# Attention rounds reordered: scores, both transposes, values; three transpose banks, one value bank

**Trace summary.** How to read it: one execution, slowest core, us unless ns; L and a number is a source line. 1 busy time by engine, 2 the same in 40 slices (tenths; PEclk the granted TensorE clock), 3 DMA queues, 4 the chain that set the end, 5 groups by cost and what they waited for, 6 DMA issues and landing times. The chain is left out here.

```text
span 2274.5 us, 40041 instructions
## 1 busy us (share of the span) xinstructions
PE 2144.8 (94%) x14945; PEld 1560.3 (69%) x14945; DVE 1747.3 (77%) x2722; ACT 1406.5 (62%) x2482; POOL 1093.6 (48%) x1367
## 2 busy tenths in 40 slices
PE   2899998899996899999999999999999999999988
PEld 2777776677774666666666666666666666666667
DVE  8877666308884888888888888888888888888655
ACT  2234343102333778887887888788788878878643
POOL 0000000404442666676667667666666766676500
PEclk7699999899997899999999999999999999999999
DMA  3000002803444122121222112121221212211255
GB/s 97 19 1 1 1 0 54 187 24 139 177 185 159 45 69 67 58 68 61 71 65 64 62 62 64 60 76 56 67 67 58 69 60 71 66 58 53 80 186 189
DMA packets 118252, 171.54 MB, mean 75 GB/s; under 512 B 34096, under 2 KB 44720, under 8 KB 117936
## 3 DMA queue, kind: packets, MB, share of 16 engines
q1 hardware_dynamic: 109360, 152.26, 22.0%
q10 hardware_dynamic: 8704, 16.78, 1.9%
HBM read 111.25 MB, written 57.74 MB: 74 GB/s over the span
## 5 line engine op out<-in xcount | busy, mean ns | idle before, releaser
L1221 DVE TENSOR_REDUCE nmax<-ps 128x1 f32<-128x1024 f32 x512 | 623.3, 1217 | 62.9 <-PE ps L1108 59.9
L1171 ACT ACTIVATE pt<-ps 128x512 f32<-128x512 f32 x768 | 461.1, 601 | 224.6 <-PE ps L1116 224.6
L1163 ACT ACTIVATE prob<-ps,nmax 128x1024 f32<-128x1024 f32 x512 | 571.2, 1116 | 10.1 <-DVE wl L1224 9.8
L1116 PEld LDWEIGHTS ps<-ident_sb,prob 128*128 128x128 f32 x4096 | 439.6, 141 | 194.5 <-issue 155.7
L1116 PE MATMUL ps<-ident_sb,prob 128*128 128x128 f32 x4096 | 561.5, 280 | 3.7 <-ACT pt L1171 3.7
L1132 PE MATMUL ps<-pt,v_all 128*64 128x256 f32 x4096 | 498.3, 385 | 0.9 <-DVE pt L1245 0.9
L1108 PE MATMUL ps<-k_hi,qa 64*128 64x512 f32 x2048 | 395.7, 423 | 22.1 <-POOL k_lo L1316 14.1
L1132 PEld LDWEIGHTS ps<-pt,v_all 128*64 128x64 f32 x4096 | 271.8, 136 | 154.3 <-issue 42.5
L797 POOL TENSOR_TENSOR rope_ab<-rope_tu 128x1024 f32<-128x1024 f32 x40 | 95.6, 2391 | 512.4 <-DVE rope_tu L892 512.4
L1245 DVE COPY pt<-ps 128x512 f32<-128x512 f32 x256 | 177.1, 692 | 163.8 <-PE ps L1116 163.7
L1303 POOL TENSOR_TENSOR prob<-prob,wl 128x192 f32<-128x192 f32 (+1 forms) x512 | 278.1, 574 | 10.0
(11 more groups left out here) (144 smaller groups left out, 2994.9 us busy)
## 6 DMA issues: line engine op xcount, KB each, us to landing
qf<-q_scr SPq DMA_DIRECT2D x256, 128.0 KB, 2.8
q_scr<-rope_ab SPq DMA_DIRECT2D x32, 512.0 KB, 3.1
c_scr<-c_st ACTq DMA_DIRECT2D x32, 512.0 KB, 2.7
c_sb<-c_scr SPq DMA_DIRECT2D x64, 256.0 KB, 2.8
r_sb<-r_scr SPq DMA_DIRECT2D x128, 128.0 KB, 2.9
o_scr<-o_t SPq DMA_DIRECT2D x64, 256.0 KB, 2.0
o<-o_scr SPq DMA_DIRECT2D x64, 256.0 KB, 3.0
k_scr<-rope_ab SPq DMA_DIRECT2D x8, 512.0 KB, 3.5
```

The lines of the kernel that those rows point to most:

```text
L1116: ins = pe.transpose(ps[:, 4 + half, (cc % 4) * P:(cc % 4 + 1) * P], prob[:, v % NU, cc * P:(cc + 1) * P], ident[:])
L1163: act.activation(prob[:, u % NU], ps[:, s0:s0 + 2, :].rearrange("p a n -> p (a n)"), ACT.Exp, bias=nmax[:, u % NU:u % NU + 1], accum_out=s ...
L1171: act.activation(pt_view(v, half), t_view(half), ACT.Copy).then_inc(t_free[half], 1)
L1221: dve.tensor_reduce(nmax[:, u % NU:u % NU + 1], src, X, ALU.max, negate=True).then_inc(max_done, 1)
```

**Starting point.**

| what | value |
| --- | --- |
| median of three runs | 2271.37 us |
| profiled execution, its own time | 2276.28 us |
| span of its trace | 2274.5 us |
| granted TensorE clock, whole span | 0.967 of full speed |
| stretch 1300 to 1700 us: TensorE busy, granted clock | 400.00 of 400 us, 1.00 |
| same stretch: VectorE, ScalarE, GpSimd busy | 342.19, 323.29, 274.73 us |
| rounds of two units in the attention phase | 256 |

**Reference program.**

```python
# B=2, T=1024, H=32 heads, HKV=8, D=64; all float32
q = apply_rope((x @ W_q).reshape(B, T, H, D), freqs)
k = apply_rope((x @ W_k).reshape(B, T, HKV, D), freqs)
v = (x @ W_v).reshape(B, T, HKV, D)
...
out_c = einsum('bhtn,bhnd->bhtd', a_c, vc)              # compressed keys, 16 blocks
a_s = softmax(einsum('bhtd,bhsd->bhts', q, kx) * scale) # all 1024 keys
out_s = einsum('bhts,bhsd->bhtd', a_s, vx)
a_w = softmax(where(window of 64 keys, logits, -inf))   # same logits
out_w = einsum('bhts,bhsd->bhtd', a_w, vx)
gates = softmax(xn @ W_gate)                            # three gates per token
out = out_c * gates[0] + out_s * gates[1] + out_w * gates[2]
return out.reshape(B, T, H * D) @ W_o
```

**Change tried.** In a round TensorE now does the scores, then the transposes of both units, then the values. The transposed halves rotate through three banks (4, 5, 7) instead of two, counted over halves; the semaphore on a free bank is split in three (first halves, second halves of even units, of odd units). Values go to one bank (6), in alternating column halves. VectorE copies each finished half out (once per four units, at the head of a round) in place of the multiplication per eight units; GpSimd does that multiplication, just ahead of its addition of the compressed part, one group later than before. ScalarE's second-half copy of the first unit comes after both exponentials.

```diff
--- before.py
+++ after.py
@@ -949,7 +949,7 @@
         NQ, NB, NR = NALL // 4, NALL // 8, NALL // 2
         LT = 10
         LV = LT + 4
-        TAIL = LV // 2 + 2
+        TAIL = LV // 2 + 3
         with ExitStack() as c:
 
             sb("room_of_qk", [P, 28 * 256 - H * D // P * DM], F32, c)
@@ -994,8 +994,10 @@
             r_in = [sem(f"r_in{n}", c) for n in range(2)]
             c_in = [sem(f"c_in{n}", c) for n in range(2)]
             t_ready = [sem(f"t_ready{n}", c) for n in range(2)]
-            t_free = [sem(f"t_free{n}", c) for n in range(2)]
+            t_taken0 = sem("t_taken0", c)
+            t_taken1 = [sem(f"t_taken1_{n}", c) for n in ("act", "dve")]
             pv_done = sem("pv_done", c)
+            taken = sem("taken", c)
             scaled = sem("scaled", c)
             o_ready = sem("o_ready", c)
             o_stored = [sem(f"o_stored{n}", c) for n in range(2)]
@@ -1017,6 +1019,10 @@
 
             def live(u):
                 return 0 <= u < NALL
+
+            def t_bank(v, half):
+
+                return (4, 5, 7)[(2 * v + half) % 3]
 
             @blk.sync
             def _(sp):
@@ -1057,7 +1063,7 @@
 
                 def load_r(y):
                     sp.wait_ge(r_stored[y % 2], 16 * (y // 2 + 1))
-                    need(sp, scaled, y - 1)
+                    need(sp, o_ready, y - 1)
                     for h in range(2):
                         n = 8 * (y % 4) + 4 * h
                         src = r_scr[y % 2, n:n + 4].rearrange("i b j -> (i b j)").unsqueeze(0).broadcast_to([D, CH])
@@ -1111,25 +1117,27 @@
                 def turn(v):
                     pe.wait_ge(comb, v + 1)
                     for half in range(2):
-                        need(pe, t_free[half], v)
+                        if half:
+                            need(pe, t_taken0, v)
+                        else:
+                            need(pe, t_taken1[v % 2], v // 2)
                         for cc in range(4 * half, 4 * half + 4):
-                            ins = pe.transpose(ps[:, 4 + half, (cc % 4) * P:(cc % 4 + 1) * P],
+                            ins = pe.transpose(ps[:, t_bank(v, half), (cc % 4) * P:(cc % 4 + 1) * P],
                                                prob[:, v % NU, cc * P:(cc + 1) * P], ident[:])
                         ins.then_inc(t_ready[half], 1)
 
                 def values(v):
 
                     q, first = v // 4, v % 4 == 0
-                    y = q // 2
                     g, b, _ = stage(v)
                     if first:
-                        for half in range(2):
-                            pe.wait_ge(t_free[half], 4 * q + 4)
-                        if q % 2 == 0:
-                            need(pe, scaled, y - 1)
+                        pe.wait_ge(t_taken0, 4 * q + 4)
+                        for n in range(2):
+                            pe.wait_ge(t_taken1[n], 2 * q + 2)
+                        need(pe, taken, q)
                     for cc in range(0 if first else 4, 4 if first else TJ):
                         for h in range(2):
-                            ins = pe.matmul(ps[D * h:D * h + D, 6 + y % 2, (q % 2) * 2 * P:(q % 2 + 1) * 2 * P],
+                            ins = pe.matmul(ps[D * h:D * h + D, 6, (q % 2) * 2 * P:(q % 2 + 1) * 2 * P],
                                             v_all[:, TJ * b + cc, D * g:D * g + D], pt[:, q % 2, cc, h, :],
                                             start=(cc == 0), stop=(cc == TJ - 1), skip_group_check=True)
                     if not first:
@@ -1142,17 +1150,16 @@
                         score(u + 1)
                     if live(u - LT):
                         turn(u - LT)
+                        turn(u - LT + 1)
                     if live(u - LV):
                         values(u - LV)
-                    if live(u - LT):
-                        turn(u - LT + 1)
 
             def pt_view(v, half):
                 q = v // 4
                 return pt[:, q % 2, 4 * half:4 * half + 4, v % 2, (v // 2 % 2) * P:(v // 2 % 2 + 1) * P]
 
-            def t_view(half):
-                return ps[:, 4 + half, :].rearrange("p (c k) -> p c k", c=4)
+            def t_view(v, half):
+                return ps[:, t_bank(v, half), :].rearrange("p (c k) -> p c k", c=4)
 
             @blk.scalar
             def _(act):
@@ -1168,7 +1175,7 @@
                     if v % 4 == 0:
                         need(act, pv_done, v // 4 - 1)
                     act.wait_ge(t_ready[half], v + 1)
-                    act.activation(pt_view(v, half), t_view(half), ACT.Copy).then_inc(t_free[half], 1)
+                    act.activation(pt_view(v, half), t_view(v, half), ACT.Copy).then_inc(t_taken1[0] if half else t_taken0, 1)
 
                 def q_high(y):
                     act.wait_ge(qf_in[y % 2], 64 * (y // 2 + 1))
@@ -1189,11 +1196,10 @@
                         copy_t(v, 0)
                     if live(u):
                         exps(u)
-                    if live(v):
-                        copy_t(v, 1)
                     if live(u):
                         exps(u + 1)
                     if live(v):
+                        copy_t(v, 1)
                         copy_t(v + 1, 0)
                     if u % 8 == 0 and live(u + 8):
                         q_high(u // 8 + 1)
@@ -1242,17 +1248,19 @@
                 def copy_t(v):
                     need(dve, pv_done, v // 4 - 1)
                     dve.wait_ge(t_ready[1], v + 1)
-                    dve.tensor_copy(pt_view(v, 1), t_view(1)).then_inc(t_free[1], 1)
-
-                def scale(y):
-                    dve.wait_ge(pv_done, 2 * y + 2)
-                    dve.wait_ge(r_in[y % 2], 32 * (y // 2 + 1))
+                    dve.tensor_copy(pt_view(v, 1), t_view(v, 1)).then_inc(t_taken1[1], 1)
+
+                def take(q):
+                    y, cols = q // 2, slice((q % 2) * 2 * P, (q % 2 + 1) * 2 * P)
+                    dve.wait_ge(pv_done, q + 1)
                     if y >= 2:
                         dve.wait_ge(o_stored[y % 2], 16 * (y // 2))
-                    dve.tensor_tensor(o_t[:, y % 2], ps[:, 6 + y % 2, :], r_sb[:, y % 2], ALU.mult).then_inc(scaled, 1)
+                    dve.tensor_copy(o_t[:, y % 2, cols], ps[:, 6, cols]).then_inc(taken, 1)
 
                 for r in range(NR + TAIL):
                     u = 2 * r
+                    if (u - LV) % 4 == 0 and live(u - LV - 4):
+                        take((u - LV) // 4 - 1)
                     if live(u):
                         peak(u)
                         peak(u + 1)
@@ -1266,8 +1274,6 @@
                         turn_r((u - 10) // 8)
                     if live(u - LT):
                         copy_t(u - LT + 1)
-                    if (u - LV) % 8 == 6 and live(u - LV):
-                        scale((u - LV) // 8)
 
             @blk.gpsimd
             def _(pool):
@@ -1303,8 +1309,11 @@
                         pool.tensor_tensor(dst, dst, w4[:, n, lo:WW], ALU.add).then_inc(comb, 1)
 
                 def final(y):
+                    pool.wait_ge(taken, 2 * y + 2)
+                    pool.wait_ge(r_in[y % 2], 32 * (y // 2 + 1))
+                    pool.tensor_tensor(o_t[:, y % 2], o_t[:, y % 2], r_sb[:, y % 2], ALU.mult).then_inc(scaled, 1)
+                    pool.wait_ge(c_in[y % 2], 16 * (y // 2 + 1))
                     pool.wait_ge(scaled, y + 1)
-                    pool.wait_ge(c_in[y % 2], 16 * (y // 2 + 1))
                     pool.tensor_tensor(o_t[:, y % 2], o_t[:, y % 2], c_sb[:, y % 2], ALU.add).then_inc(o_ready, 1)
 
                 def q_low(y):
@@ -1325,10 +1334,10 @@
                         q_low(q // 2 + 1)
                     if q % 8 == 5 and q // 8 + 1 < 2 * HKV:
                         key_low(q // 8 + 1)
-                    if q % 2 == 1 and q >= 5:
-                        final((q - 5) // 2)
+                    if q % 2 == 0 and q >= 6:
+                        final((q - 6) // 2)
                 mix(NQ - 1)
-                for y in range(NB - 2, NB):
+                for y in range(NB - 3, NB):
                     final(y)
```

**Effect.** New time over old: 0.9887, so faster.

The changed kernel takes 2246.44 us (median of four runs, 2244.28 to 2249.35) against 2271.43 us for the kernel before: a ratio of 0.9887, 95% interval 0.9875 to 0.9899, or 25 us less. The profiled execution took 2246.46 us, its span is 2244.7 us, the mean granted clock 0.966.

A forecast was written before the change was run, and what follows sets the result against it. The prediction took TensorE to bound the attention rounds and summed 2271 - 41 (change of kind) + 31 (stall) + 2 (later end of the phase) = 2263 us, with 2236 to 2292 us as the range.

The forecast's parts named there:

- the side held likelier: Whole kernel: faster by over 0.2%, chance 0.46, against 0.20 for within 0.2% and 0.34 for slower by over 0.2%.
- the likeliest case: Whole kernel: 2263 us, from 2271 us before the change.
- TensorE alone sets the round: Attention rounds, 1300 to 1700 us: TensorE is busy throughout, other engines have at least 58 of 400 us free.
- a change of kind costs about 0.16 us: TensorE's rounds: three changes of matmul kind instead of four, 0.16 us less each round, 41 us over 256 rounds.
- copying out and scaling lie off the path: VectorE and GpSimd: the moved copies and scaling fit their free time, so they don't lie on TensorE's path.
- The later end of the phase: End of the attention phase: the later scaling lengthens it by some 2 us.
- the fourth half of a round waits for ScalarE's copy of the first: Transposes: fourth half due at 1.28 us, its bank free at 1.29 us at the earliest, after ScalarE's copy.
- The size of that stall: Fourth half of each round's transposes: 0.05 to 0.2 us, likeliest 0.12, or 31 us over 256 rounds.
- The feared case: ScalarE reaches the first copy late after both exponentials; the stall grows to 0.25 us, the time ends near 2296 us.

**Why the prediction was right, and which term was off.**

The main cause: TensorE bounds the attention rounds, and the new order takes one change of kind of matmul out of each of 256 rounds. With TensorE's old order alone put back into the changed kernel, the time went back to 2271.18 us, a ratio of 1.0003 (0.9994 to 1.0013) to the kernel before: the whole gain of 25 us is the order's. The time of 2246.44 us lies in the range given (2236 to 2292 us) and on the side held likelier; the likeliest case, 2263 us, was 17 us too high: a gain of 8 us was forecast, a third of the one measured.

- That TensorE alone sets the round: right. It is busy for all of 400 us in the middle of the phase, before and after.
- That a change of kind costs about 0.16 us, 41 us in all: right. Two separate transpose groups took 2.04 us up to the next kind. With ScalarE's first copy cut to half its columns, so that nothing waits for it, 16 transposes together take 1.89 to 1.90 us, and the kernel 2231.39 us. That is 0.15 us in the transposes and 0.16 in the whole round (5.525 us before, 5.367 there), or 40 us; the kernel took 39 us less than the kernel before in its own runs (2270.37 us).
- The Trainium skill, page "TensorEngine Tiling (Array Packing)", section "Key Properties", states that changing the tiling mode drains TensorE. The trace agrees as far as it goes: scores load 64x128 weights, transposes 128x128, values 128x64, and between transposes and values no weight load runs for 0.17 us. It shows this pause in the loads and not the drain itself. That the shape is what costs, and not something else that changes with the kind of matmul, is not shown: no run changed the shape alone.
- That copying out and scaling lie off the path: right. GpSimd's load rose from 274.73 to 298.93 us of 400 in the kernel with the old order, with no change in time. The later end of the phase, put at 2 us, is 1.1 us in the traces: GpSimd's last addition ends 3.66 us after the last weight load of the values, where it was 2.53.
- That the fourth half of a round waits for ScalarE's copy of the first, since four halves of transposes share three banks: right in mechanism. With that copy shortened, the kernel took 15 us less and both kinds of round took the same time; with two banks instead of three the wait grew to 0.53 to 0.6 us and the kernel took 2376.09 us.
- The size of that stall is the term that missed: 0.12 us a round, 31 us, was predicted, and 0.03 and 0.09 us in alternate rounds, 15 us in all, was measured. What it left out is that a row of loads makes good a part of a pause. The thirteenth load starts 0.09 and 0.15 us late (1.35 and 1.41 us after the first, against 1.26 where nothing holds it up), but the load after it follows in 0.06 us where the usual distance is 0.11, and the last loads end only 0.03 and 0.09 us late.
- That the pause itself is 0.12 us on the mean, as predicted, is in part luck. The prediction had the turn of the fourth half at 1.28 us (1.26), the copy's start at 0.69 us in every round (0.70 and 0.76), the handover at 0.03 us (0.05), and a whole weight load of 0.107 us on top, for which no row shows a place. Its 0.107 us is 0.86 us divided by eight loads; the loads overlap, last 0.14 us and start 0.11 us apart.
- With the terms as measured (40 us less for the change of kind, 15 us more for the stall, 1 us more at the end of the phase) the sum is 2271 - 40 + 15 + 1 = 2247 us.
- The feared case, ScalarE reaching the first copy late, did not come: in two rounds of the changed kernel's trace, one of each kind, it had been idle for 0.43 and 1.56 us before that copy, waiting for TensorE.

The copy starts 0.06 us later in every second round in the kernel before too. There the round read for the forecast has 0.69 us, and the round ahead of it 0.76 (1306.12 - 1305.36):

```profile
1305.36 0.86 PEld L1116 LDWEIGHTS ps<-ident_sb,prob 128*128 128x128 f32 x8 [0.36 <-issue]
...
1306.12 0.60 ACT L1171 ACTIVATE pt<-ps 128x512 f32<-128x512 f32 x1 [0.88 <-PE ps L1116]
```

So both starts could be read before the change. Why they differ stays open. In the later ones ScalarE's program has one more wait, for an earlier group's values; that this costs the 0.06 us was not tried.

**What to carry to other kernels.**

Where TensorE bounds a loop and mixes several kinds of matmul, count the changes of kind in a turn of the loop and read each one's price from the start-to-start times: here 0.15 us, 256 times. Grouping like with like pays only as far as PSUM banks are free: set the time at which a reused bank is due against the end of its copy, in each kind of round, and count the part that remains as the stall. Moving work off an engine that the bound engine does not wait for, as here between VectorE and GpSimd, is worth what it makes room for, a bank, and nothing by itself.

**What the runs showed of the hardware.**

- A 128x128 transpose's weight load lasts 0.141 us, but in a row of them the loads start 0.11 us apart, and the second follows the first after 0.06. Without a stall a row of 16 lasts 1.73 us: 0.06 + 14 x 0.109 + 0.141.
- A stall inside such a row costs less than its length, as the load after the pause again follows in 0.06 us: 0.09 us late at the thirteenth load became 0.03 us at the end of the row, 0.15 us became 0.09.
- The semaphore waits that stand between the halves of such a row cost nothing when they are met already: with the copy shortened, the row of 16 had no gap at any of them.
- ScalarE's copy of 128x256 from PSUM takes 0.39 us, of 128x512 0.60 us: half the columns save a third of the time.
